# Row maxima of four heads in one step, other first and last steps, and a new order of steps

**Profile.** How to read it: one execution, slowest core, us unless ns; L and a number is a source line. 1 busy time by engine, 2 the same in 40 slices (tenths; PEclk the granted TensorE clock), 3 DMA queues, 4 the chain that set the end, 5 groups by cost and what they waited for, 6 DMA issues and landing times.

```text
span 455.6 us, 6316 instructions; the slowest of 8 cores (445.7 to 455.6 us)
## 1 busy us (share of the span) xinstructions
PE 404.4 (89%) x2404; PEld 260.1 (57%) x2404; DVE 245.4 (54%) x329; ACT 222.2 (49%) x327; POOL 140.8 (31%) x91
## 2 busy tenths in 40 slices
PE   0379889799998799899989899999999899899995
PEld 0258453444443545355667656476457678688884
DVE  3645965666768955331457488664614455531221
ACT  2322355356557156724823444626975754444440
POOL 4080406503803540560000000000354785444431
PEclk9999979799999799957999999999999999999999
DMA  8256560000000000600320716000220220001001
GB/s 197 83 132 146 132 146 2 0 1 0 0 1 2 0 0 1 140 1 1 85 55 1 197 35 138 1 1 2 70 70 6 79 57 1 1 4 42 2 0 46
DMA packets 11997, 21.42 MB, mean 47 GB/s; under 512 B 2368, under 2 KB 2368, under 8 KB 11840
## 3 DMA queue, kind: packets, MB, share of 16 engines
q1 hardware_dynamic: 11968, 21.02, 18.5%
HBM read 7.38 MB, written 1.05 MB: 19 GB/s over the span
## 4 chain that ended last, share of the span: by engine, by line
PE 75%; DVE 12%; ACT 5%; issue 4%; DMA 2%; SPq 1%; DVEq 0%; ACTq 0%
PE ps_slots L807 12%; PE ps_acc L663 10%; PE ps_slots L774 9%; DVE tops L1175 7%; PE ps_slots L608 7%; PE ps_acc L677 6%; PE ps_slots L609 6%; PE ps_slots L610 6%; PE ps_acc L608 3%; PE ps_acc L610 3%; PE ps_acc L609 3%; DMA probs<-mats_dram 2%; PE ps_slots L874 2%; PE ps_slots L705 2%; DVE act_lo L1209 1%
## 5 line engine op out<-in xcount | busy, mean ns | idle before, releaser
L1175 DVE TENSOR_REDUCE tops<-ps_slots 128x2 bf16<-128x1024 f32 (+2 forms) x112 | 121.0, 1112 | 60.4 <-PE ps_slots L774 42.4
L977 ACT ACTIVATE probs<-ps_slots 128x1024 f32<-128x1024 f32 (+3 forms) x70 | 62.6, 919 | 53.9 <-PE ps_slots L807 41.2
L774 PE MATMUL ps_slots<-stacks 96*128 96x512 f32 (+2 forms) x224 | 74.6, 429 | 14.2 <-DVE tops L1175 6.5
L807 PE MATMUL ps_slots<-stacks 97*128 97x512 f32 (+3 forms) x224 | 76.5, 428 | 2.7 <-DVE res_norm L1228 1.0
L774 PEld LDWEIGHTS ps_slots<-stacks 96*128 96x128 f32 x224 | 39.7, 206 | 44.1 <-DVE tops L1175 17.3
L807 PEld LDWEIGHTS ps_slots<-stacks 97*128 97x128 f32 x224 | 41.4, 202 | 34.3 <-issue 21.9
L581 POOL TENSOR_TENSOR stacks<-x_in,stacks 128x512 fp32r<-128x512 f32 x16 | 20.9, 1331 | 125.7 <-ACT stacks L1041 125.7
L587 POOL TENSOR_TENSOR w_lo<-nat,w_hi 128x512 fp32r<-128x512 f32 x32 | 41.3, 1291 | 51.6 <-ACT w_hi L1063 51.6
L599 POOL TENSOR_TENSOR psums<-psums,probs 128x2048 f32<-128x2048 f32 x8 | 36.7, 4588 | 62.3 <-ACT probs L977 61.7
L1287 DVE SCALAR_TENSOR_TENSOR nat<-ps_slots,nat 128x512 f32<-128x512 f32 x32 | 22.1, 691 | 55.8 <-PE ps_slots L610 47.6
L1063 ACT CAST w_hi<-nat 128x512 fp32r<-128x512 f32 x32 | 19.8, 620 | 46.5 <-DVE nat L1287 46.5
(11 more groups left out here) (157 smaller groups left out, 645.0 us busy)
## 6 DMA issues: line engine op xcount, KB each, us to landing
stacks<-nat SPq DMA_DIRECT2D x96, 128.0 KB, 2.4
x_in<-experts_dram SPq DMA_DIRECT2D x16, 256.0 KB, 2.8
x_in<-x_in_dram SPq DMA_DIRECT2D x4, 256.0 KB, 4.8
probs<-mats_dram SPq DMA_DIRECT2D x2, 512.0 KB, 8.2
probs<-mats_dram SPq DMA_DIRECT2D x1, 1024.0 KB, 10.3
out_dram<-res_norm SPq DMA_DIRECT2D x2, 512.0 KB, 2.8
sel_w<-sel_dram SPq DMA_DIRECT2D x1, 32.0 KB, 7.7
gnw<-norm_dram SPq DMA_DIRECT2D x1, 2.0 KB, 7.0
```

The costliest lines, as they stand in the source:

```text
L774: mm = pe.matmul(acc[:, HALF * e:HALF * e + n_keys], q_st[0:MID, g, j, P * i:P * i + P], k_st[0:MID, g, j, HALF * kh:HALF * kh + n_keys], ...
L807: mm = pe.matmul(at[:, a:HALF], k_st[0:MID + 1, g, j, P * k:P * k + P], q_st[0:MID + 1, g, j, HALF * hf + a:HALF * hf + HALF], start=True, ...
L977: done(act.activation(tile_of(s)[:, e:e + 2, a:HALF], acc[:, :, a:HALF], ACT.Exp, scale=SCALE), s)
L1175: done(dve.reduce_max(tops[:, kh, 2 * pr:2 * pr + 2, i], acc[:, :, 0:cols(st, i, kh)], AX_X), s)
```

**Timings so far.**

| what | before |
| --- | --- |
| time, median of 3 runs | 455.34 us (454.52 to 458.15) |
| profiled execution: its time / span of its slowest core (core 6) | 457.29 us / 455.6 us |
| busy: TensorE, VectorE, ScalarE, GpSimd | 404.4, 245.4, 222.2, 140.8 us |
| chain that ended last: TensorE, VectorE, ScalarE, DMA | 75%, 12%, 5%, 2% |
| mean granted TensorE clock, core 6 | 0.955 |
| start of the first score tile, of the first row step after it, of the first mix | 31.34, 56.3, 62.10 us |
| ScalarE rounds three constants, then waits for the weights | 6.01 to 6.7 us, then 4.09 us |
| last two additions on VectorE, store of 512 KB to landing | 0.69 and 0.68 us, 2.8 us |

**Computes.**

```python
# L0: group norm, attention over T = 1024 positions, 8 heads of 32 channels, residual
xn = group_norm(xf, norm_w, norm_b)                      # xf: [8, 256, 1024]
q, k, v = split(einsum('oc,bct->bot', qkv_w, xn) + qkv_b)
weight = softmax(einsum('bct,bcs->bts', q * scale, k * scale))
x = xf + proj_w @ (weight @ v) + proj_b
# L1: layer norm and causal attention over the same positions
t = tokens(x)                                            # [8, 1024, 256]
t = t + attention(layer_norm(t), W_Q, W_K, W_V, W_O, causal)
# L1: layer norm and a mixture of 32 experts of 64 units, the best 2 of each token
sel = sigmoid(layer_norm(t) @ expert_sel.T)
w = top_2_of(sel)
out = t + einsum('teh,te,ehv->tv', relu(einsum('td,edh->teh', layer_norm(t), keys)), w, values)
```

**Change tried.** The maxima of the four heads of a group go into one `row` step: four matmuls, each with the maxima of four heads as its stationary tile, write four rows on partitions 96 to 99. One copy on ScalarE puts these four rows under the queries of every head, and the keys of head j have a one in row j and zeros elsewhere, written by two copies on ScalarE in place of two memsets on GpSimd. `mix` steps read 100 partitions. The tiles of probabilities that GpSimd adds up are 1, 2, 4, 5 instead of 1, 2, 3, 4. The first two weight matrices are split one by one, and VectorE makes the lower part of the first between two steps of the norm; the norm has fewer small instructions; the upper part of the normed image comes straight from the image on ScalarE, one channel tile at a time, beside VectorE's copy. The last products of the experts are ordered by channel tile, and the store of each half goes out in two parts. The order of steps is new.

```diff
-ADDED = {(0, 0): (1, 2, 3, 4), (0, 1): (1, 2, 3, 4)}
+ADDED = {(0, 0): (1, 2, 4, 5), (0, 1): (1, 2, 4, 5)}
...
 ORDER = (
-    "q10 w10 t1 q2 t1 q1 t1 q1 t1 q2 t2 q1 t2 q1 t2 q2 t1 q1 t2 q1 t1 q1 t2 r1 t2 m1 r1 t1 m1 t1 m1 t2 m2 t1 m2 "
-    "t2 m2 t3 m1 t1 r1 t1 m1 t2 m2 t2 m1 t2 m2 t1 r1 t1 m2 t1 n1 t1 l1 m3 t1 m2 t4 m1 t2 m2 t1 m1 t2 m2 t1 r1 t3 "
...
-    "x3 p3 x2 l1 x1 l1 x1 p1 l1 p2 x1 l1 x2 p1 l1 x1 p1 x4 l1 x2 p1 x1 l1 x5 l2 x39 "
+    "q3 w10 q7 w4 t3 q1 t1 q2 t1 q1 t1 q2 t1 q1 t1 q1 t1 q1 t1 q1 t1 q1 t3 q1 t2 q1 w10 t1 r1 w8 t1 m1 t1 m2 t1 "
+    "m2 t1 m1 t1 m2 t1 m1 t2 m1 t1 m1 t2 m1 t1 m1 t4 m1 t2 m2 r1 n1 m1 t1 m1 t1 l1 m2 t1 m3 t2 m2 t1 m1 t1 m1 t3 "
...
+    "p1 x1 l1 x1 p1 l1 x3 l2 x41 "
 )
...
                 out += [("top", st, g, pr, i, kh) for kh in key_halves]
-            out += [("peak", st, g, pr, hf)] if len(key_halves) > 1 else []
+        out += [("peak", st, g, hf)] if len(key_halves) > 1 else []
         return early + [s for s in out if s not in early]
     def rows(self, st, g, hf):
-        return [("row", st, g, pr, hf) for pr in range(HEADS_PER_GROUP // 2)]
+        return [("row", st, g, hf)]
...
-                    hold(acc_read, no["acc"][s])
-                    sp.dma_start(out.rearrange("(k p) t -> p k t", p=P)[:, :, half(hf)],
-                                 x_res[:, :, half(hf)]).then_inc(stored[hf], 16)
+                    for k in range(CT):
+                        if k == 0:
+                            hold(summed, hf + 1)
+                        else:
+                            hold(acc_read, no["acc"][s])
+                        sp.dma_start(out[P * k:P * k + P, half(hf)], x_res[:, k, half(hf)]).then_inc(stored[hf], 16)
             for hf in range(NH):
-                sp.wait_ge(stored[hf], 16)
+                sp.wait_ge(stored[hf], 16 * CT)
...
-            pool.wait_ge(acts_lo, 2)
-            for g in range(CT):
-                if g > 0:
-                    pool.wait_ge(fills, g)
-                pool.memset(f(k_st[MID:MID + 1, g, :, :]), 1.0).then_inc(fills, 1)
-            pool.wait_ge(fills, CT)
             pool.memset(pad_sel[:], -1.0).then_inc(fills, 1)
-            pool.wait_ge(fills, CT + 1)
+            pool.wait_ge(fills, 1)
-                    pool.wait_ge(weights_lo, n)
+                    if n > 1:
+                        pool.wait_ge(weights_lo, n - 1)
                     pool.wait_ge(weights_in[n], 16)
-                    pool.wait_ge(weights_hi, n + 1)
+                    pool.wait_ge(weights_hi, n)
                     pool.tensor_tensor(lower, source, f(weights(w_hi, n)[0]), ALU.subtract).then_inc(weights_lo, 1)
...
                     pe.wait_ge(out_read, len(no["norm"]))
-                for ct in range(CT):
-                    mm = split(ps_acc[:, ct, :], expert(j, CT + ct), (gated_hi[:, j % GATES, :], gated_lo[:, j % GATES, :]),
-                               j == 0, j == ET - 1)
-                mm.then_inc(downed, 1)
+                def down(i, ct):
+                    return split(ps_acc[:, ct, :], expert(i, CT + ct), (gated_hi[:, i % GATES, :], gated_lo[:, i % GATES, :]),
+                                 i == 0, i == ET - 1)
+                if hf == NH - 1 and j >= ET - 2:
+                    mm = down(j, 0)
+                    if j == ET - 1:
+                        mm.then_inc(ended, 1)
+                        down(ET - 2, 1).then_inc(downed, 1)
+                        down(ET - 1, 1).then_inc(downed, 1)
+                    return
+                down(j, 0)
+                down(j, 1).then_inc(downed, 1)
-                    pe.wait_ge(weights_hi, 1)
+                    pe.wait_ge(turned_hi, 1)
                     acc = bank(next(u for u in steps[steps.index(s):] if slotted(u)))[:, 0:HALF]
...
-                    key = ("parts", hf) if st else ("split", hf)
-                    pe.wait_ge(acts_lo, no["acts"][key])
-                    pe.wait_ge(weights_lo, 3 if st else 1)
+                    if st:
+                        pe.wait_ge(acts_lo, no["acts"][("parts", hf)])
+                        pe.wait_ge(weights_lo, 2)
+                    else:
+                        pe.wait_ge(turned_lo, 1 + "qk".index(w))
                     acc = bank(s)
                     for k in range(CT):
+                        if not st:
+                            pe.wait_ge(split_lo, CT * hf + k + 1)
                         mm = split(acc, parts(m, k, P * g, P * g + P),
...
                 elif kind == "row":
-                    _, st, g, pr, hf = s
+                    _, st, g, hf = s
                         for i in range(PH - 2, PH):
-                            read(("top", st, g, pr, PH * hf + i, 0))
+                            read(("top", st, g, 1, PH * hf + i, 0))
                     acc = bank(s)
-                    for e in range(2):
-                        for i in range(PH):
-                            mm = pe.matmul(acc[MID:MID + 1, HALF * e + P * i:HALF * e + P * i + P],
-                                           tops[:, 0, 2 * pr + e, PH * hf + i:PH * hf + i + 1], minus_bf[:],
-                                           start=True, stop=True)
+                    for i in range(PH):
+                        mm = pe.matmul(acc[MID:MID + G, P * i:P * i + P], tops[:, 0, :, PH * hf + i], minus_bf[:],
+                                       start=True, stop=True)
                     filled(mm, s)
-                        pe.wait_ge(fills, g + 1)
-                        pe.wait_ge(row_ready, no["row"][("row", st, g, 0 if kind == "mix" else 1, hf)])
+                        pe.wait_ge(picked, g + 1)
+                        pe.wait_ge(row_ready, no["row"][("row", st, g, hf)])
                     a = first(st, hf, k)
                         at = acc[:, HALF * e:HALF * e + HALF]
-                        mm = pe.matmul(at[:, a:HALF], k_st[0:MID + 1, g, j, P * k:P * k + P],
-                                       q_st[0:MID + 1, g, j, HALF * hf + a:HALF * hf + HALF],
+                        mm = pe.matmul(at[:, a:HALF], k_st[0:MID + G, g, j, P * k:P * k + P],
+                                       q_st[0:MID + G, g, j, HALF * hf + a:HALF * hf + HALF],
                                        start=True, stop=not diag)
...
             act.copy(mask_kq_r[:], mask_kq).then_inc(rounded, 1)
+            for g in range(CT):
+                act.copy(k_st[MID:MID + G, g, :, :],
+                         ident[MID:MID + G, MID:MID + G].unsqueeze(2).broadcast_to([G, G, T])).then_inc(picked, 1)
+            def upper_weights(m):
+                act.wait_ge(weights_in[0], 16)
+                act.copy(w_hi[:, m, :, :].rearrange("p k c -> p (k c)"), staged[:, m, :]).then_inc(turned_hi, 1)
                     n = s[1]
+                    if n == 0:
+                        upper_weights(0)
+                        continue
                     act.wait_ge(weights_in[n], 16)
...
                     inverse_root(small[:, 5, :, 0], small[:, 4, :, 0], gn_root)
+                    upper_weights(1)
                 elif kind == "split":
-                    act.wait_ge(xt_ready, no["split"][s])
-                    act.copy(act_hi[:, :, half(hf)], xt[:, :, :]).then_inc(acts_hi, 1)
+                    act.wait_ge(offsets, 1)
+                    for k in range(CT):
+                        act.activation(act_hi[:, k, half(hf)], x_in[:, k, half(hf)], ACT.Identity,
+                                       bias=small[:, 7, k, 0:1], scale=small[:, 6, k, 0:1]).then_inc(split_hi, 1)
                 elif kind == "qk":
...
                 elif kind == "row":
-                    _, st, g, pr, hf = s
+                    _, st, g, hf = s
                     b, n = slot_of(s)
-                    acc = full(s).rearrange("p (e t) -> p e t", e=2)
-                    done(act.copy(q_st[MID:MID + 1, g, 2 * pr:2 * pr + 2, half(hf)], acc[MID:MID + 1, :, :]), s)
+                    acc = full(s)
+                    done(act.copy(q_st[MID:MID + G, g, :, half(hf)],
+                                  acc[MID:MID + G, :].unsqueeze(1).broadcast_to([G, G, HALF])), s)
...
+            def lower_weights(m):
+                dve.wait_ge(weights_in[0], 16)
+                dve.wait_ge(turned_hi, m + 1)
+                dve.tensor_tensor(w_lo[:, m, :, :].rearrange("p k c -> p (k c)"), staged[:, m, :],
+                                  f(w_hi[:, m, :, :]).rearrange("p k c -> p (k c)"), ALU.subtract).then_inc(turned_lo, 1)
             for s in steps:
                 kind = s[0]
-                if kind == "weights":
-                    if s[1] > 0:
-                        continue
-                    lower, source = weights(w_lo, 0)
-                    dve.wait_ge(weights_in[0], 16)
-                    dve.wait_ge(weights_hi, 1)
-                    dve.tensor_tensor(lower, source, f(weights(w_hi, 0)[0]), ALU.subtract).then_inc(weights_lo, 1)
-                elif kind == "stats":
+                if kind == "stats":
```

(80 more changed lines are left out.)

**Effect.** Change in run time: -2.9%.

| | before | after |
| --- | --- | --- |
| undisturbed runs of the new kernel | | 441.13, 441.35, 441.44 us |
| ratio to before, 95% interval | 1 | 0.9714 [0.9667, 0.9761], 13.0 us of 455.4 |
| a core with about the same mean clock: span, clock | core 2: 446.1 us, 0.974 | core 6: 439.3 us, 0.973 |
| slowest core of a run: span, clock | core 6 of the profile: 455.6 us, 0.955 | 439.4 to 439.7 us, 0.969 to 0.973 |

The change makes the kernel 2.9% faster. In most of its runs (17 of 20, and in the profiled one) two or more cores of a die were held at a lower clock, which puts the plain median of all 20 at 456.86 us; the ratio leaves such runs out, and the trace after is read on core 6, whose die was undisturbed.

The account below looks back on a forecast made before the run. The prediction took TensorE as the limit where the row step acts, and a chain from the weights' arrival over ScalarE and VectorE before the first score tile. Sum: 455.3 - 8 - 1.5 - 1 = 445 us, range 437 to 453.

Parts of the forecast that it names:

- The row steps: Sixteen steps of eight matmuls become eight of four: 16 us of TensorE to about 4, counted as 8 us gained.
- The discount to two thirds: Of 12 us less TensorE row work only 8 us counted, since first units wait for VectorE maxima and transfers.
- The two busy shares: TensorE busy 43.70 of 45 us and 51.74 of 52 us where the row step acts, read as its limit.
- The first steps: Before the first score tile: earlier norm, split by channel tile, warm-up ahead, against ScalarE's ones; net gain 1.5 us.
- The copies of the ones: At the start, two ScalarE copies of 4,096 elements, about 7.5 us, reaching the weights over 3 us later.
- The ten warm-up matmuls: Put ahead of the first projections, whose first matmuls should then take 0.23 us instead of 0.43.
- The 22 added warm-up matmuls: Extra TensorE work of 5 us at 0.23 us each, expected to fall into waits.
- The last steps: At the kernel's end, one addition and half of the store move under TensorE's last products, about 1 us gained.
- The strongest way to the other side: Exponentials wait 2 us in each of eight units, start 3 us late: about 462 us; chance of slower 0.07.

**Why the prediction came out, and where its sum was wrong.**

**The main cause.** The change made the kernel 13.0 us faster (ratio 0.9714), and what it removed that counts most are waits of VectorE behind GpSimd. While GpSimd adds two SBUF tiles (4.5 us each), a VectorE operation with two SBUF inputs stands still: two of twelve joinings of maxima took 3.48 and 3.17 us instead of 0.16, a finishing operation of 0.75 us took 4.51 us. TensorE then waited 3.05 and 3.96 us for maxima and came back at half clock (a granted clock of 0.5), for 4 to 8 us each time. With only two small edits to the kernel before (a one-input reduction for the joining, and one half's additions begun a tile later), and nothing else of the change, the kernel became 15.9 us faster, ratio 0.9651. These edits also ended most of a third wait of TensorE, 2.14 us while transfers were being issued, which on the slowest core of before was followed by 17 us of half clock; that this wait follows from the others is not shown. The change reached the two operations in two ways: one row step for four heads needs six joinings instead of twelve, and the new order puts those and the finishing operations where hardly any addition runs: none took more than 0.6 us over its median, and two operations of the division beside them 1.0 us. Neither was enough alone: the new steps in the old order, without the added warm-up matmuls, won 2.0 us (a finishing operation still took 4.5 us), the new order with the old steps won nothing (ratio 1.0025; a joining still took 2.71 us), and that order with one-input joinings won 7.3 us.

The Trainium skill, page "SBUF — State Buffer", section "Who interferes with whom", says that a VectorE instruction with two SBUF inputs contends with a GpSimd instruction that reads SBUF, because its second input comes through an interface that the two engines share, and that the one that comes later blocks, while a reduction on trn2 does not contend. The trace agrees: 3.48 us and an end within 0.03 us of GpSimd's for two inputs, 0.17 us in all twelve for one.

**Direction and size: right, the size in part by luck.** 445 us with 437 to 453 was forecast; the ratio makes it 442.4 us (0.9714 x 455.4). The forecast put 8 of its 10.5 us on TensorE's smaller row work, and most of the gain came from elsewhere.

**The row steps, 8 of the 10.5 us forecast: mis-sized, and this is the step that failed.** The count was right: 128 row matmuls became 32, and ScalarE's copies became eight of 1.86 us. The price was wrong. The forecast took 1.01 us for every one of the sixteen row steps of before, and so 16 us in all and 12 us saved. But the row it read is the one step of sixteen that ran at half clock; on the same core the other fifteen took 0.61 us or less each. All 128 matmuls together kept TensorE busy for 10.0 us, and the 32 of the new kernel for 3.1, so 6.9 us were saved and not 12. The discount to two thirds, for work that is not on the path, came out about right: with the row matmuls put back to 128 in the changed kernel, TensorE had 5.4 us more to do, and 3.5 us came back. The two busy shares that were to show TensorE as the limit, 43.70 of 45 us and 51.74 of 52 us, came from stretches at full clock; the waits of 3 to 4 us and the half clock lay outside them.

**What the sum left out.** It had no term for the waits behind GpSimd and for the clock. Both stood in the profile of before: a granted clock of 0.5 to 0.8 in five slices of the page, and joinings whose longest duration was twenty times their median. The total came out near the forecast because the missing term and the oversized one nearly made up for each other.

**The first steps, 1.5 us forecast: about right for the first score tile, for partly other reasons.** The copies of the ones took 7.1 us, as counted, and ScalarE reached the weights at 13.83 us. The first score tile started 1.1 us earlier (30.20 after 31.34). The ten warm-up matmuls ahead of the projections helped less than was hoped: they took 0.46 us each, twice the 0.23 us of later ones, and the next three matmuls still took 0.43 us; without them nine did.

**The 22 added warm-up matmuls, forecast to fall into waits: better than that.** Without them the kernel took 444.8 us and was 3.3 us slower by the ratios, on intervals that overlap. They fill the wait for the first row step, and the first unit then ran at a granted clock of 1.00 instead of 0.93. The Trainium skill, page "TensorE: Matmul & The Clock Gate", section "What's actually happening", has the throttled clock as the default state, which activity releases; here the trace agrees: the first unit's mixes ran with a mean granted clock of 1.00 where TensorE had been kept busy and of 0.93 where it had waited 2.9 us for the first row's maxima.

**The last steps, 1 us forecast: right.** From TensorE's last product to the end it went from 4.7 to 3.3 us.

**The strongest way to the other side: real in part.** It said that each unit's exponentials would wait for all maxima and one long copy, 2 us in each unit, and that the start would come 3 us later, and made it 462 us; that sum left out the 2.5 us counted for the first and last steps. The later start came: the first mix, which now waits for the maxima of four heads, began at 61.70 us, after 58.60 on the same core before, although the first score tile was earlier. The waits came in the old order only: there, with the same steps, TensorE waited 2.9 us for a row's maxima and 2.04, 1.38 and 0.90 us for the copies of three rows, and all that the new steps save came to 2.0 us of time. In the new order TensorE's longest wait between the first mix and the end of the fourth unit was 1.0 us.

**What stays open.** The single effects do not add up: 3.5 us for the row matmuls, 3.3 for the warm-up matmuls, 1.1 and 1.3 for the first and last steps, 1.9 for the choice of tiles that GpSimd adds, and 15.9 for the two edits to the kernel before, against 13.0 in all. The second stage became 8.0 us longer (126.1 to 134.1 us on cores of equal mean clock). Half clock is part of it: a core that had none there took 129.6 us. How the rest divides between steps moved there from the first stage and new waits was not tried. Why the same wait of 2.14 us was followed by 4 us of half clock on one core and 17 on another is not known either, and it bears on the time, which the slowest core sets.

**What to carry to other kernels.**

For each line of VectorE, look at the longest duration beside the median: a small operation that once lasts as long as a GpSimd operation may be waiting for it. Here a reduction with one input, or a GpSimd operation begun a little later, took the wait away. Price a TensorE wait with the half clock that follows it. Price removed TensorE work from the busy time of all its rows, as one row may have run at half clock (1.01 us here, where fifteen others took 0.61 us or less). When a change has new steps and a new order, neither half need be worth anything alone.

**What the runs showed of the hardware.**

Waits of TensorE of 2.1 to 4.0 us were followed by 4 to 8 us at a granted clock of 0.5, the lower of the two levels, 1.2 GHz, and on one core by 17 us, in which TensorE was busy all the time. Cores of one run differ by it: two cores of the changed kernel took 433.8 us at a mean clock of 0.988 and 439.3 us at 0.973, with the same instructions. Two held-up operations of 128x8 elements, 0.16 us each when free, cost 5.0 us of 455 (2.0 to 7.9 by the interval). And warm-up matmuls can come too late to help in full: after ten of them, 4.63 us at 0.46 us each, three more matmuls took 0.43 us, where without them nine did.
